# When GpSimd gathers the next pair's keys, and when TensorE turns them

## What was changed

Five edits, all in the attention.

- **Pair 2's gathers** start with chunk 2 instead of chunk 0, and every later pair's four steps later than before. A table `PACE` gives the number of exponentials from the first gather's to each other's: steps of two, but for two steps of one, so that the last comes 22 exponentials behind the first instead of 24.
- **The opening.** Pair 1's gathers wait for maxima: gather s for the (4s - 2)th. Behind the sixth of them GpSimd waits until six have landed and copies pair 0's values (`prep_v(0)`), then issues the other seven.
- **The loop of pairs.** The three instructions of `columns` are divided: each stands behind one of the first three gathers of the pair. `weighted` stands behind the fifth gather instead of ahead of the first, and the gathers no longer wait for the scaled sums of an earlier pair (`o_norm`).
- **The keys' turn** moves from behind step 2 of the second chunk to behind the shared step at step 5, in front of unit 14 (`TURN_AT`). For pair 1 it moves from chunk 1's step 2 to that chunk's end.
- **ScalarE's copy** of the turned keys stands ahead of the exponential of step 6 instead of step 3 (for pair 1 behind it).

```diff
-GATHER_FROM = [0, 0, 0] + [NQ * (i - 2) + 1 for i in range(3, NP)]
-TURN_AFTER = 7
+PACE = [0, 1, 3, 5, 7, 9, 11, 13, 15, 17, 19, 20, 22]
+GATHER_FROM = [0, 0, 2 * KSTEPS] + [KSTEPS * (NQ * (i - 2) + 1) + 5 for i in range(3, NP)]
+TURN_AT = {(2, 0): 1}
+TURN_AT.update({(NQ * (i - 1) + 1, 14): i for i in range(2, NP)})
...
-            if j == TURN_AFTER and n % NQ == 1 and n // NQ + 1 < NP:
-                ring.append(("turn", n // NQ + 1))
+            if (n, j) in TURN_AT:
+                ring.append(("turn", TURN_AT[n, j]))
...
-                    pool.wait_ge(o_norm, 2 * (i - 2))
                 for s in tiles:
                     if i >= 2:
-                        pool.wait_ge(exp_done, KSTEPS * GATHER_FROM[i] + 2 * s + 1)
+                        pool.wait_ge(exp_done, GATHER_FROM[i] + PACE[s])
+                    elif i == 1 and s >= 1:
+                        pool.wait_ge(s_reduced, 4 * s - 2)
...
-                pool.wait_ge(prep_ready, max(i, 1))
                 if i >= 1:
+                    pool.wait_ge(prep_ready, i)
                     pool.wait_ge(v_ready, i)
...
-            gathers(1)
+            gathers(1, range(6))
+            pool.wait_ge(prepared0, 2)
+            pool.wait_ge(gathered, 16 * 6)
+            prep_v(0)
+            pool.wait_ge(v_ready, 1)
+            gathers(1, range(6, STEPS))
             prep(1)
-            pool.wait_ge(prepared0, 2)
-            prep_v(0)
             prep_v(1)
...
             for i in range(2, NP):
-                if AHEAD <= i + 1 < NP:
-                    columns(i + 1)
                 if i >= AHEAD:
                     index(i)
                     pool.wait_ge(idx_ready, i + 1)
-                elif i + 1 >= AHEAD:
-                    pool.wait_ge(columns_late, 3)
+                for s in range(3):
+                    gathers(i, range(s, s + 1))
+                    if AHEAD <= i + 1 < NP:
+                        columns(i + 1, s)
+                gathers(i, range(3, 5))
                 if i >= 3:
                     weighted(i - 3)
-                gathers(i)
+                gathers(i, range(5, STEPS))
                 prep(i)
                 prep_v(i)
...
-                if n % NQ == 1 and n // NQ + 1 < NP:
-                    copy_kt(n // NQ + 1)
                 weights(n, 3, 2)
...
                 weights(n, 5, 4)
+                if n % NQ == 1 and NQ < n < NQ * (NP - 1):
+                    copy_kt(n // NQ + 1)
                 weights(n, 6, 4)
+                if n == 1:
+                    copy_kt(1)
...
-                    if k == 2 and n % NQ == 1 and n // NQ + 1 < NP:
-                        turn_k(n // NQ + 1)
...
                         weigh_shared(n)
+                        if n % NQ == 1 and NQ < n < NQ * (NP - 1):
+                            turn_k(n // NQ + 1)
+                    if k == 6 and n == 1:
+                        turn_k(1)
```

More of the change, by code:

```diff
@@ L624, in _, with columns @@
             gathers(0, range(EARLY, STEPS), gathered_late)
-            gathers(1)
+            gathers(1, range(6))
[4 more added lines that the diff above has]
+            gathers(1, range(6, STEPS))
             prep(1)
-            pool.wait_ge(prepared0, 2)
-            prep_v(0)
             prep_v(1)
-            def columns(i):
+            def columns(i, step):
                 done = 3 * (i - AHEAD)
-                pool.wait_ge(idx_mm, i - AHEAD + 1)
-                pool.wait_ge(v_ready, i - 1)
                 by_code_of = B1[:, i % AHEAD].rearrange("p t e c -> p (t e) c")
@@ L637, in columns @@
                 shape = [P, NT * 2, CODES]
[L638 to L646, removed]
+                if step == 0:
+                    pool.wait_ge(idx_mm, i - AHEAD + 1)
+                    pool.wait_ge(v_ready, i - 1)
+                    nc.gpsimd.tensor_tensor(by_code_of, key_of[:, i, :, :].rearrange("p t (e a) -> p (t e) a", a=1)
+                                            .to_broadcast(shape),
+                                            cc("code").rearrange("p (h c) -> p h c", h=1).to_broadcast(shape),
+                                            ALU.subtract).then_inc(columns_late, 1)
+                elif step == 1:
+                    pool.wait_ge(columns_late, done + 1)
+                    nc.gpsimd.tensor_scalar(by_code_of, by_code_of, 0.0, None, ALU.is_equal).then_inc(columns_late, 1)
+                else:
+                    pool.wait_ge(columns_late, done + 2)
+                    nc.gpsimd.tensor_tensor(by_tile, by_tile, token.rearrange("p (t c) -> p t c", c=1)
+                                            .to_broadcast([P, NT, 2 * CODES]), ALU.mult).then_inc(columns_late, 1)
             def index(i):
@@ L650, in index @@
                 pool.wait_ge(v_ready, i)
-                if i + 1 < NP:
-                    pool.wait_ge(columns_late, 3 * (i + 1 - AHEAD + 1))
+                pool.wait_ge(columns_late, 3 * (i - AHEAD + 1))
                 nc.gpsimd.tensor_tensor(rows16[:, :], rows16[:, :], row_add[:, STEPS * i:STEPS * (i + 1)], ALU.add)\
```

## The computation

```python
attn = jnp.einsum('bhqd,bhkd->bhqk', q, k) / jnp.sqrt(jnp.float32(D))
k_keep = max(1, int(tgt_len * SPARSITY))
rs_t = jnp.transpose(routing_scores, (0, 2, 1))
_, top_idx = jax.lax.top_k(rs_t, k_keep)
...
sparse = jnp.where(keep[:, :, None, :], attn, NEG_INF)
w = jax.nn.softmax(sparse.astype(jnp.float32), axis=-1).astype(q.dtype)
out = jnp.einsum('bhqk,bhkd->bhqd', w, v)
```

## Baseline

| what | before |
|---|---|
| time, median of 3 runs | 525.98 us (523.41 to 526.09) |
| span of the profiled execution | 558.4 us |
| TensorE busy | 451.8 us (81%) |
| VectorE busy | 396.4 us (71%) |
| ScalarE busy | 311.3 us (56%) |
| GpSimd busy | 217.7 us (39%) |
| gathers (line 562) | 104, together 106.8 us of GpSimd |

### One profiled run, no edit

The page is one execution under the profiler, slowest core; times in us unless marked ns, Lnnn a source line. Parts: engine busy times, 40 slices in busy tenths (PEclk is TensorE's granted clock), DMA queues, the critical chain, the costliest instruction groups (busy, mean ns, idle before and its releaser), DMA issues.

```text
span 558.4 us, 9397 instructions
## 1 busy us (share of the span) xinstructions
PE 451.8 (81%) x3252; PEld 221.0 (40%) x3253; DVE 396.4 (71%) x1063; ACT 311.3 (56%) x457; POOL 217.7 (39%) x301
## 2 busy tenths in 40 slices
PE   4674754789999997998999899999999770769665
PEld 4341621223433432443434333333333270658564
DVE  8788864758986996787689668888889558134323
ACT  3435000357785785676578567778778740446333
POOL 3100576523414375266248425442003000655643
PEclk9878555569997999999799989999999955788878
DMA  7034300620100100100010010010000040211100
GB/s 230 0 126 118 82 6 6 217 90 4 32 2 6 33 3 5 30 6 6 3 32 3 6 32 2 6 33 2 2 2 0 22 133 0 76 41 42 44 17 12
DMA packets 20207, 21.11 MB, mean 38 GB/s; under 512 B 5740, under 2 KB 15792, under 8 KB 20160
## 3 DMA queue, kind: packets, MB, share of 16 engines
q1 hardware_dynamic: 14704, 16.12, 9.6%
q0 software_dynamic: 5168, 4.00, 3.9%
q10 hardware_dynamic: 288, 0.39, 0.2%
HBM read 14.41 MB, written 7.27 MB: 39 GB/s over the span
## 4 chain that ended last, share of the span: by engine, by line
PE 67%; DVE 16%; issue 7%; another core or an unknown queue 3%; DMA 2%; ACT 2%; POOL 1%; SPq 0%; POOLq 0%; DVEq 0%; ACTq 0%
PE OP L1501 17%; PE ST L1485 13%; PE ST L1461 6%; PE SC L1439 6%; PE SC L1437 6%; DVE tile_max L1067 5%; PE SC L1620 4%; PE ST L1631 3%; DVE PR L937 2%; PE OP L1509 2%; PE SC L1391 2%; DMA QS<-MT 2%; PE OP L1586 1%; PE SC L1441 1%
## 5 line engine op out<-in xcount | busy, mean ns | idle before, releaser
L1067 DVE TENSOR_REDUCE tile_max<-SC 128x1 f32<-128x410 f32 (+1 forms) x512 | 271.4, 577 | 74.9 <-PE SC L1437 49.2
L791 ACT ACTIVATE PR<-ST 128x1024 f32<-128x1024 f32 (+1 forms) x224 | 208.7, 962 | 62.4 <-PE ST L1485 57.0
L562 POOL DMA_INDIRECT G<-kv_dram,idx x104 | 106.8, 1027 | 169.0 <-ACT PR L791 108.8
L1485 PE MATMUL ST<-QS,KT 51*128 51x512 bf16 (+1 forms) x416 | 112.8, 403 | 3.6 <-DMA QS<-MT 2.7
L1501 PE MATMUL OP<-PR,VS 128*32 128x512 f32 x768 | 111.2, 653 | 0.4 <-ACT PR L791 0.4
L1437 PE MATMUL SC<-KT,QS 48*128 48x410 bf16 x256 | 80.6, 370 | 8.5 <-DVE tile_max L1067 4.5
L1485 PEld LDWEIGHTS ST<-QS,KT 51*128 51x128 bf16 (+1 forms) x416 | 30.2, 97 | 55.5 <-issue 39.3
L1439 PE MATMUL SC<-KT,QS 48*128 48x409 bf16 x128 | 47.3, 370 | 4.0 <-DVE tile_max L1067 1.1
L1441 PE MATMUL SC<-KT,QS 48*128 48x358 bf16 x128 | 43.4, 339 | 5.8 <-DVE tile_max L1067 3.7
L1620 PE MATMUL SC<-HT,PR 128*128 128x128 f32 x184 | 29.9, 316 | 18.3 <-issue 15.7
L686 POOL DMA_INDIRECT KV<-rows_dram,owner x23 | 24.3, 1054 | 50.5 <-DVE owner L1273 43.8
(11 more groups left out here) (257 smaller groups left out, 555.2 us busy)
## 6 DMA issues: line engine op xcount, KB each, us to landing
kv_dram<-KV SPq DMA_DIRECT2D x4, 512.0 KB, 2.9
WE<-in_w_fc SPq DMA_DIRECT2D x1, 2048.0 KB
WE<-in_w_proj SPq DMA_DIRECT2D x1, 2048.0 KB
G<-kv_dram,idx POOLq DMA_INDIRECT x104
q_parts_dram<-QP SPq DMA_DIRECT2D x3, 512.0 KB, 3.7
QS<-q_parts_dram SPq DMA_DIRECT2D x16, 96.0 KB
X<-in_x SPq DMA_DIRECT2D x4, 256.0 KB, 6.1
QS<-q_parts_dram SPq DMA_DIRECT2D x16, 64.0 KB
```

The costliest lines, as they stand in the source:

```text
L562: pool.indirect_dma_start(G[:, i % 2, slot_of(s), :], None, kv_dram, bass.IndirectOffsetOnAxis(ap=idx[:, i, s:s + 1].bitcast(U32), axis=0) ...
L791: nc.scalar.activation(PR[:, k, 0:cols], ST[:, (KSTEPS * n + k) % 2, 0:cols], ACT.Exp, scale=float(D) ** -0.5).then_inc(exp_done, 1)
L1067: v.tensor_reduce(tile_max[:, n % 2, at_col:at_col + 1], bank(RING_AT["unit", u])[:, 0:410 - f], AX.X, ALU.max).then_inc(s_reduced, 1)
L1485: last = mm(ST[:, at_step % 2, 512 * e:512 * e + 512], KT[rows, i % 2, P * tile:P * tile + P], QS[rows, i % 2, CHUNK * c:CHUNK * (c + 1)], ...
```

## On the chip

Change in run time: -0.7%.

The changed kernel takes 523.91 us, the median of 20 runs (516.34 to 529.42), beside 524.38 for 20 runs of the kernel before. The ratio given with it is 0.993 (95% interval 0.990 to 0.996); two more comparisons gave 0.995 (0.991 to 0.998) and 0.996 (0.993 to 1.000). These ratios leave out runs more than 1.5% above a kernel's own fastest, which takes more from the changed kernel's wide spread than from the other's, so the plain medians lie closer together than the ratio. Over all runs here the means are 524.1 (106 runs of before, its longest of 563.17 left out) and 522.65 (44 of after). So the change is a gain, of 0.5 to 3.7 us according to the way of comparing: about half a percent, at the edge of what can be told.

What follows compares the result with a forecast made beforehand. TensorE was taken to set the pace, busy 9.37 of a quiet chunk's 9.48 us. Terms of -1.35 us on engines and -1.6 of stalls, -2.95 in all, took 525.98 to 523.0; range 513 to 529, the forecast's own 517.4 to 525.2.

Steps and rivals of the forecast that it cites:

- Profile against clock: Whole kernel: the profile's 32.4 us beyond the timed median are stalls and tail pieces, absent from timed runs.
- Stalls: Idle stretches in third chunks, list chunks and opening: the change removes 1.6 us of them, from 0 to 7.2.
- rival 2: Timed runs hold no stalls, and the columns take back the turn's gain: 525 to 527 us, chance 0.20.
- The forecast of 533 for the new profile: Changed kernel's profiled span: about 533 us, from 558.4 less 19.1, 5 and 1.35.
- the tail's pieces: Kernel's end: six waits of about 3.3 us each, 19.8 together, untouched by the change and kept in the new profile.
- The turn, -2.35: Second chunks: a turn costs 0.46 instead of 0.79 us for six pairs, 0.42 for pair 1; sum -2.35.
- Pair 2's keys, +0.5: Chunk 5: TensorE waits 0.5 us for pair 2's keys, 1.7 if the rows land slowly.
- Columns, +0.5: Third chunks: moved GpSimd instructions hold VectorE's subtractions, 0.5 us for three pairs together, between 0.24 and 3.6.
- the prediction's upper end of 1.2 us a chunk: Third chunks: the most that GpSimd's column instructions, holding VectorE's subtraction, were to cost in each, from 0 to 1.2.
- The opening, 0: Kernel's start: reordering gathers and values gains 0 without stalls, since the opening never waits for GpSimd's row.
- Rival 3 (late keys): TensorE at the turn: keys come late in every pair, so the kernel is slower, 530.8 us, chance 0.13.
- The room of 2.2 us behind the last gather: Pairs 3 to 7, at the turn: keys have 2.2 us to spare, 1.0 with slow landing, so no wait.

Runs made afterwards that it cites:

- before_again: The kernel before, unedited, profiled and timed once more: median 523.6 us, ratio 1.001 to before.
- weighted_only: The kernel before with the sums' scaling behind the fifth gather and the gathers' wait for scaled sums left out: 523.4 us, ratio 1.000.
- spread_list: The changed kernel with the sixteen list-finding products divided into five, five and six between step 3's units: 523.6 us, ratio 0.998 to before.
- burst13: The kernel before with all 13 gathers of a pair due with the first one's exponential: 531.9 us, ratio 1.013.
- after_old_turn: The changed kernel with the keys' turns and ScalarE's copy back at their old places: 571.8 us, ratio 1.086 to before.
- turn_only: The kernel before with only the keys' turn and ScalarE's copy at their new place: 524.6 us, ratio 1.000.

## Looking back

### Why the prediction came out as it did

The forecast of 523.0 is near the measured 523.9 and inside its own range, and the way, slightly faster, is right. Its sum was -1.35 on the engines and -1.6 of stalls. It counted from 525.98, the median of three runs, where 20 runs give 524.38. At equal clock the runs show -2.3: turn -1.2, opening -0.6, gathers spread -0.5, each ± 0.7. They add up to the whole, but only the turn's is clear of zero, and the later gathers and the divided columns have no run of their own. Step by step:

- **Profile against clock: right.** The choice on which the forecast rested was that the 32.4 us between profile and timed runs are the stalls. before_again shows it: 525.7 of span, no stall. Of the 32.7 us between the two traces 19.0 lie in the tail, 4.6 ahead of the first copy of sums and 9.2 in the chunks. The 3.3 us of the two list chunks were no stalls: in before_again the list chunks take 13.1 to 13.8 too. Time outside the span hardly comes in: the run timed at 519.57 us spans 517.7. By the page that the prediction quoted ("Runtime: NRT & Kernel Launch" in the Trainium skill, section "The ~15µs preamble/postamble breakdown") 9 to 15 us would lie around a kernel; the timed figure of this case holds 1.9 of them.
- **Stalls, -1.6: wrong in size.** They are 0 in ordinary runs, the lower end of 0 to 7.2, and rival 2's first half. weighted_only and the third chunks of before_again show it. The forecast of 533 for the new profile fell for a related reason: it kept the tail's pieces, as if the next profiled execution would be of the same kind.
- **The turn, -2.35: right in mechanism, about half in size.** 0.46 instead of 0.79 was worked out for a turn, and 9.97 less 9.48 is 0.49. But of the seven turns only five gain these 0.3 us. Chunk 5 takes 10.26 to 10.34, and chunk 1, which should have won 0.37 from pair 1's turn, takes 10.4 to 10.8 where before_again has 10.27: in the first trace TensorE waits 0.72 us there for pair 1's keys. Alone, the turn gives 1.2 of the 2.35 at equal clock.
- **Pair 2's keys, +0.5: right.** TensorE waits 0.56 us at L1462, and 2.7 us more of room remove it.
- **Columns, +0.5: wrong in size.** In the changed kernel's three traces no subtraction takes more than 0.37 us. The timeline around the start of chunk 10 shows why:

```profile
199.28 2.50 POOL L652 TENSOR_SCALAR B<-B 128x896 f16<-128x896 f16 x1
...
201.34 0.16 DVE L1093 TENSOR_TENSOR NM<-NM 128x8 f32<-128x8 f32 x1
...
201.90 0.16 DVE L1096 TENSOR_TENSOR NM<-NM 128x8 f32<-128x8 f32 x1
...
203.09 1.70 POOL L655 TENSOR_TENSOR B<-B,C 128x896 f16<-128x896 f16 x1
```

With the columns divided by gathers, the split falls beside the second instruction (a tensor and a number, line 652) or just behind it, and not beside the first or the third, which have two tensors. The prediction asked how long a hold may last, and neither which of the three instructions holds nor whether they meet the split at all. That they don't meet is a matter of a microsecond: in spread_list, with the same columns, they do. Where they meet, there and in burst13, the prediction's upper end of 1.2 us a chunk is near TensorE's wait (1.16 to 1.46), but with the clock the chunk is 4 to 5 us longer.
- **The opening, 0: wrong in mechanism; its size can't be told from zero.** The step said that GpSimd's row is never what the opening waits for, since chunk 0 ends with a wait of 6.79 us for the maxima's rows. That wait was long in a trace in which the opening had stalled for 6.4 us, and in which GpSimd, which hadn't, had its values done. In an ordinary execution the values come last by 4.47 us. The stall had hidden them twice over. It brought TensorE later (the first trace has the values at 103.0 us, and TensorE first uses them at 108.2), and it brought the load of the experts' weights later, which SyncE issues behind the first rows of maxima. First before_again, then the first trace:

```profile
101.54 0.62 POOL L579 TENSOR_TENSOR G<-G,BG 128x208 f32<-128x208 f32 x1 [5.56 <-DMA G<-kv_dram,idx]
```

```profile
97.34 0.62 POOL L579 TENSOR_TENSOR G<-G,BG 128x208 f32<-128x208 f32 x1 [1.46 <-issue]
```

The last gather is issued at 94.98 and 94.88, at the same time in both. The load of the weights is issued at 95.03 in before_again and at 101.58 in the first trace, and GpSimd starts the preparation 5.56 us behind that gather in the one and 1.46 in the other. (That the load is what holds up the gathers fits all four traces with the old opening and an early load, 5.6 to 5.8 us; no run tests it alone.) So the term is 3 us at the end of chunk 0 and -0.6 ± 0.7 timed.
- **Rival 3 (late keys): not what happened, and too cheap.** It counted a microsecond of waiting as one. In after_old_turn the waits for keys cost twice their length, because work at the lower clock follows them. The room of 2.2 us behind the last gather was right: pairs 3 to 7 show no wait.

That the total came out so near is partly luck: the stalls were taken 1.6 too high, the turn 1.1, the opening 0.6 too low, the columns 0.5 too dear, the start lay 1.6 above the median of 20 runs, and no term stood for the clock.

### What to carry to other kernels

Before a forecast is built on a profile, set its span beside the timed runs: if it is longer by more than they differ, the waits that make the difference are probably not in them, and what such a wait covers (here the wait for the values) is hidden from view. Where TensorE sets the pace, look at the granted clock behind each wait of it: where it fell here, the wait cost two to four times its length. When half a percent is in question, compare kernels at equal mean clock too, and say what the change itself may do to the clock. Where two engines' instructions hold each other (here a two-tensor instruction of GpSimd and VectorE's split), their places in the program decide it: ask of a moved instruction which of the other engine's it now stands beside.

### What the runs showed of the hardware

The columns' two-tensor instructions on GpSimd held VectorE's subtraction to their own end in all 13 places of these traces where it starts beside one of them, within 0.03 us. In three more (spread_list, after_old_turn) it had started 0.4 to 0.8 us ahead, beside a gather, and still ended with the columns' instruction, after 2.2 to 2.5 us. Beside the one-tensor instruction it took 0.16 us in 42 of 51 places, and 0.60 in the nine where it starts some 0.35 us behind the other's start.

A wait of TensorE of 1.44 us cost 5 us of its chunk at a granted clock of 0.65, and a wait of 5.19 us cost 10 at 0.66; behind waits of 0.56 (the changed kernel's chunk 5) and 0.67 us (turn_only's chunk 9) the chunk's clock stayed at 1.00. The clock also falls without any long wait, in chunks with sixteen small products more (PE busy 12.92 of 13.27 us, clock 0.87), and moving these apart didn't change it; but not always: the first trace has such a chunk at 1.00 (11.44 us). What made the one execution of before stall beside its gathers stays open: the same gathers in a row, and thirteen of them, did nothing of the kind in the traces of ordinary runs.
